# Expert layers on blocks of 256 and 128 rows instead of 256 rows alone, with a fourth load buffer and an earlier release of the down product's bank

**Profile.** How to read it: one execution, slowest core, us unless ns; L and a number is a source line. 1 busy time by engine, 2 the same in 40 slices (tenths; PEclk the granted TensorE clock), 3 DMA queues, 4 the chain that set the end, 5 groups by cost and what they waited for, 6 DMA issues and landing times. The chain is left out here.

```text
span 2580.2 us, 44176 instructions
## 1 busy us (share of the span) xinstructions
PE 2345.7 (91%) x15048; PEld 1786.2 (69%) x15048; DVE 2234.6 (87%) x4680; ACT 1657.2 (64%) x2873; POOL 1497.4 (58%) x1073
## 2 busy tenths in 40 slices
PE   6995699848999999999999999999999999949995
PEld 3553588725777777777777777777777777638884
DVE  6766577769999999999999999999999999847776
ACT  2464333346777777788778778787778887724333
POOL 0145344416666666667668766666876766643443
PEclk8997899968999999999999999999999999969997
DMA  8721566464453445344322333232422342015665
GB/s 206 214 71 41 157 190 186 146 171 99 107 124 83 102 104 126 83 98 100 92 61 70 85 89 77 61 77 67 108 68 61 77 93 61 9 59 177 192 189 176
DMA packets 171280, 281.10 MB, mean 109 GB/s; under 512 B 33292, under 2 KB 124818, under 8 KB 171056
## 3 DMA queue, kind: packets, MB, share of 16 engines
q1 hardware_dynamic: 161392, 259.31, 39.5%
q0 software_dynamic: 9664, 18.97, 2.1%
HBM read 118.15 MB, written 63.31 MB: 70 GB/s over the span
## 5 line engine op out<-in xcount | busy, mean ns | idle before, releaser
L2334 POOL TENSOR_TENSOR b_prob<-b_prob,b_weight 128x1024 f32<-128x1024 f32 x512 | 958.9, 1905 | 505.4 <-DVE b_weight L2292 504.3
L2262 DVE TENSOR_REDUCE b_bmax<-b_score 128x16 f32<-128x1024 f32 x512 | 620.7, 1212 | 43.7 <-PE b_score L2113 28.8
L2214 ACT ACTIVATE b_prob<-b_score,b_neg_m 128x1024 f32<-128x1024 f32 x512 | 582.1, 1137 | 77.5 <-DVE b_neg_m L2270 75.9
L2249 DVE TENSOR_REDUCE b_bsum<-b_prob 128x16 f32<-128x1024 f32 x512 | 605.6, 1202 | 0.0
L2199 ACT ACTIVATE b_pT<-b_turn 128x512 f32<-128x512 f32 x1024 | 560.7, 609 | 62.7 <-PE b_turn L2126 54.1
L2126 PE MATMUL b_turn<-ident,b_prob 128*128 128x128 f32 x4096 | 532.0, 273 | 3.8 <-ACT b_pT L2199 3.8
L2126 PEld LDWEIGHTS b_turn<-ident,b_prob 128*128 128x128 f32 x4096 | 479.1, 141 | 74.8 <-ACT b_pT L2199 4.0
L2113 PE MATMUL b_score<-b_KH,b_QS 128*128 128x512 f32 x1024 | 478.1, 467 | 16.8 <-ACT b_prob L2214 14.7
L2093 PE MATMUL b_acc<-b_pT,b_V 128*64 128x256 f32 x4096 | 470.3, 382 | 0.0
L2113 PE MATMUL b_score<-b_KL,b_QS 128*128 128x512 f32 x1024 | 405.2, 396 | 0.0
L2093 PEld LDWEIGHTS b_acc<-b_pT,b_V 128*64 128x64 f32 x4096 | 282.5, 137 | 150.9 <-issue 21.3
(11 more groups left out here) (310 smaller groups left out, 2968.2 us busy)
## 6 DMA issues: line engine op xcount, KB each, us to landing
f_e_w<-f_weights SPq DMA_DIRECT2D x78, 776.0 KB
f_sorted<-zeros SPq DMA_DIRECT2D x172, 193.5 KB, 5.3
b_KH<-b_k_high SPq DMA_DIRECT2D x128, 256.0 KB
b_KL<-b_k_low SPq DMA_DIRECT2D x128, 256.0 KB
b_QS<-b_q_high SPq DMA_DIRECT2D x64, 256.0 KB, 3.8
b_QS<-b_q_low SPq DMA_DIRECT2D x64, 256.0 KB, 4.8
b_hb<-b_hT SPq DMA_DIRECT2D x31, 512.0 KB
f_e_z<-f_sorted SPq DMA_DIRECT2D x78, 129.0 KB
```

The costliest lines, as they stand in the source:

```text
L2214: act.activation(prob[r % 4][k][:], score[k % 2][:], ACT.Exp, bias=neg_m[r % 2][:, k:k + 1]).then_inc(prob_ready, 1)
L2249: dve.tensor_reduce(bsum[r % 2][:, k, :], prob[r % 4][k][:].rearrange("p (n c) -> p n c", c=KV_BLOCK), AX, ALU.add).then_inc(sum_ready, 1)
L2262: maxima = chain.mark(dve.tensor_reduce(bmax[r % 2][:, k, :], score[k % 2][:].rearrange("p (n c) -> p n c", c=KV_BLOCK), AX, ALU.max))
L2334: pool.tensor_tensor(tile, tile, weight[r % 2][:, k, :].unsqueeze(2).to_broadcast([P, NB, KV_BLOCK]), ALU.mult).then_inc(scaled, 1)
```

**Old kernel.**

- median of 3 runs: 2585.88 us (2584.54 to 2587.15)
- profiled execution, its own time: 2582.26 us
- its span in the trace: 2580.2 us
- TensorE busy: 2345.7 us (91%)
- VectorE busy: 2234.6 us (87%)
- ScalarE busy: 1657.2 us (64%)
- GpSimd busy: 1497.4 us (58%)
- first expert stage, first up product to last down product: 277.4 us to 511.3 us
- second expert stage: 2318.5 us to 2551.5 us
- loads of weights in both: 78, of 776.0 KB in the page's account

**Reference program.**

```python
def _expert(x, g, b, W1, b1, W2, b2, Wo, bo):
    x = _layernorm(x, g, b)
    x1 = x @ W1 + b1                       # 128 -> 512
    x2 = jnp.clip(x @ W2 + b2, -20.0, 20.0)
    hidden = jnp.clip(x1 * (x2 * jax.nn.sigmoid(x2)), -10000.0, 10000.0)
    return jnp.clip(hidden @ Wo + bo, -10000.0, 10000.0)
...
xf = _layernorm(x.reshape(-1, Dd), ln_g, ln_b)
scores, idx = jax.lax.top_k(xf @ router_w, 2)
gate = jax.nn.softmax(scores, axis=-1)
gates_e = jnp.zeros((N, E), xf.dtype).at[jnp.arange(N)[:, None], idx].add(gate)
out = sum over e of gates_e[:, e] * _expert(xf, ...e)
```

**Patch.** The 39 blocks of 256 rows become 31 of 256 and 9 of 128, 40 in all, in a fixed mixed order: a small one after every three or four full ones, and a small one last. The table gives the full blocks as before; a new class `SmallBlocks` computes expert and place of the small ones on VectorE at the start of the expert stage. Operations on a small block take 128 rows. Weights, bias and rows have four buffers instead of three, and the loads of weights are issued two blocks ahead; in the start of a stage the first block's weights are loaded ahead of its rows. The down product waits for a new signal, `py_taken`, given when the bias is added and before the clamp. In VectorE's order of a block the product of chunk 0 now comes ahead of the clip of chunk 1, and the finish of an earlier block ahead of the copy of the row numbers.

```diff
-ROWS = 256
-BLOCKS = (2 * BATCH * SEQ - EXPERTS) // ROWS + EXPERTS
+PAIRED = 2 * BATCH * SEQ
+ROWS, SMALL = 256, 128
 MOST = BATCH * SEQ // ROWS
+UNITS_AT_MOST = (PAIRED - EXPERTS) // SMALL + EXPERTS
+FULL_BLOCKS = PAIRED // ROWS - 1
+SMALL_BLOCKS = max(UNITS_AT_MOST - 2 * FULL_BLOCKS, EXPERTS)
+BLOCKS = FULL_BLOCKS + SMALL_BLOCKS
 PLACES = EXPERTS * MOST + 1
 UP, BIAS, DOWN = 0, 2 * HIDDEN, 2 * HIDDEN + 4 * HC
 WIDE = DOWN + HC * D
...
+class SmallBlocks:
+
+
+    N_CONSTS = 3
+
+    def __init__(self, sb, sem, plan):
+        E8 = EXPERTS
+        self.plan = plan
+        self.number, self.owner, self.at = (sb("small_" + n, [P, SMALL_BLOCKS])[:] for n in ("number", "owner", "at"))
+        self.origin, self.step = (sb("small_" + n, [P, E8])[:] for n in ("origin", "step"))
+        self.full_ends, self.small_ends, self.base = (sb("small_" + n, [P, E8 + 1])[:] for n in ("full_ends", "small_ends", "base"))
+        self.ended, self.steps = (sb("small_" + n, [P, SMALL_BLOCKS, E8])[:] for n in ("ended", "steps"))
+        self.consts, self.ready = sem("small_consts"), sem("small_ready")
+
...
+    def vector(self, dve, chain):
+
+        E8, blocks, ends = EXPERTS, self.plan.blocks, self.plan.ends
+        link, tt, ts, stt = chain.link, dve.tensor_tensor, dve.tensor_scalar, dve.scalar_tensor_tensor
+        full, small = self.full_ends[:, 1:E8 + 1], self.small_ends[:, 1:E8 + 1]
+        base = self.base[:, 0:E8]
+        dve.memset(self.full_ends[:, 0:1], 0.0)
+        dve.memset(self.small_ends[:, 0:1], 0.0)
+        dve.tensor_tensor(small, ends[:, 0:E8], ends[:, E8:2 * E8], ALU.add)
+        link(ts(full, ends[:, E8:2 * E8], float(FULL_BLOCKS), None, ALU.min))
+        link(stt(small, full, -2.0, small, ALU.mult, ALU.add))
+        dve.wait_ge(self.consts, self.N_CONSTS)
+        link(tt(base, full, self.full_ends[:, 0:E8], ALU.subtract))
+        link(stt(base, base, 2.0, self.small_ends[:, 0:E8], ALU.mult, ALU.subtract))
+        link(tt(base, base, self.origin, ALU.add))
+        link(tt(self.step, self.base[:, 1:E8 + 1], base, ALU.subtract))
+        most = [P, SMALL_BLOCKS, E8]
+        link(tt(self.ended, small.unsqueeze(1).to_broadcast(most), self.number.unsqueeze(2).to_broadcast(most), ALU.is_le))
+        link(dve.tensor_reduce(self.owner, self.ended, AX, ALU.add))
+        link(tt(self.steps, self.ended, self.step.unsqueeze(1).to_broadcast(most), ALU.mult))
+        link(dve.tensor_reduce(self.at, self.steps, AX, ALU.add))
+        link(tt(self.at, self.at, self.number, ALU.add))
+        ts(blocks[:, 0, FULL_BLOCKS:BLOCKS], self.owner, float(E8 - 1), None, ALU.min).then_inc(self.ready, 1)
+        ts(blocks[:, 1, FULL_BLOCKS:BLOCKS], self.at, self.base[:, 0:1], float(2 * (PLACES - 1)), ALU.add, ALU.min).then_inc(self.ready, 1)
+
+    def known(self, eng):
+        eng.wait_ge(self.ready, 2)
...
+def block_tiles():
+
+
+    tiles = []
+    for s in range(SMALL_BLOCKS):
+        fulls = -(-FULL_BLOCKS * (s + 1) // SMALL_BLOCKS) + (FULL_BLOCKS * s // -SMALL_BLOCKS)
+        tiles += [ROWS // P] * fulls + [SMALL // P]
+    return tiles
+
+
 class ExpertSems:
 
-    DEEP = 3
+    DEEP, LOADS_DEEP = 3, 4
 
     def __init__(self, sem):
...
 
     QB = ROWS // P
-    DEEP = ExpertSems.DEEP
+    DEEP, AHEAD = ExpertSems.DEEP, ExpertSems.LOADS_DEEP
...
+        tiles = block_tiles()
+        assert len(tiles) == BLOCKS and tiles.count(QB) == FULL_BLOCKS
+        full = [n == QB for n in tiles]
+        entry = [full[0:t].count(True) if full[t] else FULL_BLOCKS + full[0:t].count(False) for t in range(BLOCKS)]
...
-                def step(j, t, i):
-
-                    nxt, ahead = (i + 1) % DEEP, (i + 2) % DEEP
-                    e = expert(t + 1) if t + 1 < BLOCKS else None
-                    at = place(t + 2) if t + 2 < BLOCKS else None
-                    if t + 1 < BLOCKS:
-                        if t >= 2:
-                            sp.wait_ge(down_done, blocks_before + t - 1)
-                        load_weights(nxt, e)
-                    if t + 2 < BLOCKS:
-                        if t >= 1:
-                            sp.wait_ge(turned, blocks_before + t)
-                        if t >= 2:
-                            sp.wait_ge(y_ready, blocks_before + t - 1)
-                        elif t == 1:
-                            sp.wait_ge(x1_taken, chunks_before + 2)
-                        load_rows(ahead, at)
-                    if t + 1 < BLOCKS:
-                        if t + 2 >= BLOCKS:
-                            sp.wait_ge(y_ready, blocks_before + t - 1)
-                        load_bias(nxt, e)
-
-                e, at = expert(0), [place(i) for i in range(2)]
-                load_rows(0, at[0])
+                    if t == full.index(False):
+                        small.known(sp)
+                    return sp.value_load(blocks[0:1, 1, bass.ds(entry[t], 1)], min_val=0, max_val=(PLACES if full[t] else 2 * PLACES) - 1)
+
+                def load_weights(t, e):
+                    sp.dma_start(weights[t % AHEAD][:], folded.weights[bass.ds(e * P, P), :]).then_inc(w_loaded[t % AHEAD], 16)
+
+                def load_rows(t, at):
+                    if full[t]:
+                        mine, src = z[t % AHEAD][:], by_full[bass.ds(at, 1), :, :, :].rearrange("a p q d -> (a p) q d")
+                    else:
+                        mine, src = z[t % AHEAD][:, 0, :], by_small[bass.ds(at, 1), :, :].rearrange("a p d -> (a p) d")
+                    sp.dma_start(mine, src).then_inc(z_loaded[t % AHEAD], 16)
+
+                def load_bias(t, e):
+                    sp.dma_start(bo[t % AHEAD][:], w["L0_ffn_bo"][bass.ds(e, 1), :].rearrange("a d -> (a d)").partition_broadcast(P))\
+                      .then_inc(bo_loaded[t % AHEAD], 16)
+
+                def step(t, i):
+
+                    nxt = t + 2
+                    if nxt == BLOCKS or nxt == BLOCKS + 1:
+                        return
+                    e, at = expert(nxt), place(nxt)
+                    if nxt >= AHEAD:
+                        sp.wait_ge(down_done, blocks_before + nxt - AHEAD + 1)
+                    load_weights(nxt, e)
+                    if nxt >= AHEAD:
+                        sp.wait_ge(turned, blocks_before + nxt - AHEAD + 1)
+                    if nxt == AHEAD:
+                        sp.wait_ge(x1_taken, chunks_before + 2)
+                    if nxt > AHEAD:
+                        sp.wait_ge(y_ready, blocks_before + nxt - AHEAD)
+                    load_rows(nxt, at)
+                    if nxt >= AHEAD:
+                        sp.wait_ge(y_ready, blocks_before + nxt - AHEAD + 1)
+                    load_bias(nxt, e)
+
+                e = expert(0)
                 load_weights(0, e)
-                load_rows(1, at[1])
+                load_rows(0, place(0))
+                load_rows(1, place(1))
                 load_bias(0, e)
+                e = expert(1)
+                load_weights(1, e)
+                load_bias(1, e)
                 every(step)
...
-                    pe.matmul(p2[deep][:, 0:ROWS], up_w(i, 1, c), zT[i][:], start=True, stop=True).then_inc(x2_done, 1)
-                    pe.matmul(p1[deep][:, 0:ROWS], up_w(i, 0, c), zT[i][:], start=True, stop=True).then_inc(up_done, 1)
+                    pe.matmul(p2[deep][:, 0:rows_of[t]], up_w(t, 1, c), zT[i][:, 0:rows_of[t]], start=True, stop=True).then_inc(x2_done, 1)
+                    pe.matmul(p1[deep][:, 0:rows_of[t]], up_w(t, 0, c), zT[i][:, 0:rows_of[t]], start=True, stop=True).then_inc(up_done, 1)
...
                         pe.wait_ge(back_ready, blocks_before + t + 1)
                         if t >= 1:
-                            pe.wait_ge(y_ready, blocks_before + t)
+                            pe.wait_ge(py_taken, blocks_before + t)
...
-                def step(j, t, i):
-                    pe.wait_ge(w_loaded[i], loads_before + 16 * (j + 1))
+                def step(t, i):
+                    landed(pe, w_loaded, t)
                     pe.wait_ge(zT_ready, blocks_before + t + 1)
                     up(t, i, 0)
                     if t + 1 < BLOCKS:
-                        turn_rows(j + (i + 1) // DEEP, t + 1, (i + 1) % DEEP)
+                        turn_rows(t + 1)
                     up(t, i, 1)
                     up(t, i, 2)
                     up(t, i, 3)
-                    for q in range(QB):
-                        if t >= 1:
+                    if t >= 1:
+                        for q in range(tiles[t - 1]):
                             down(t - 1, (i - 1) % DEEP, q)
...
                     if t >= DEEP:
-                        dve.wait_ge(stored[i], 16 * QB * j)
-                    chain.link(dve.tensor_tensor(y[i][:], py[:, 0:ROWS].rearrange("p (q d) -> p q d", d=D),
-                                                 bo[i][:].unsqueeze(1).to_broadcast([P, QB, D]), ALU.add))
```

(105 more changed lines are left out.)

105 lines of the change are left out of this document (48 added, 57 removed).

**Estimate beforehand.** The prediction took TensorE, busy 204.23 of 210 us, to bound the expert stages. Its terms, 12.5 + 9 - 1, gave 20.5 us a stage, 41 us for both: 2545 us, range 2528 to 2564.

**After the run.** Change in run time: -1.8%.

| | before | after |
|---|---|---|
| median | 2585.86 us (2584.54 to 2587.15) | 2539.03 us (2537.03 to 2541.51) |
| span of the profiled execution | 2580.2 us | 2536.1 us |
| first expert stage, first up product to the first load of the stage behind it | 277.40 to 517.21, 239.8 us | 278.04 to 493.02, 215.0 us |
| second expert stage, the same | 2318.47 to 2557.37, 238.9 us | 2294.28 to 2513.18, 218.9 us |

The ratio is 0.982, with a 95% interval of 0.9804 to 0.9836: 46.8 us less.

What follows compares the result with a forecast made beforehand.

Steps and rivals of the forecast that it cites:

- The small blocks: Expert stages: nine small blocks at an estimated 3.8 us, 34.2 in all, replace eight of 5.84, gaining 12.5 us a stage.
- The period of a full block: TensorE's wait for VectorE's chunk 0 product: new order and earlier bank release cut 5.84 to about 5.55 us, 9 a stage.
- The loads, a term put at nothing: Weight loads in expert stages: loads two blocks ahead cover small blocks, but gain nothing by themselves.
- The start: Start of each expert stage: longer table and reordered start cost about 1 us; the small blocks' table mostly runs hidden.
- The way to the other side: VectorE: small blocks last 5.8 us, nine cost 52 against 46.7, Silu wait keeps the stall; about 2597 us; slower 0.03.

**Why the sum of the prediction held, and what it had wrong.**

**The main cause.** The time fell by 46.8 us, from 2585.86 to 2539.03 us, where 2545 us was forecast, because TensorE, which bounds the expert stages, has less to do in them and waits less: in 190 us of the first stage its weight loads stood idle 2.9 us for VectorE's products, where it was 14.7 before. Two terms carry it. Nine blocks of 128 rows at 3.72 us each replace eight of 256 at 5.84 us, 46.7 - 33.5 = 13.2 us in each of two stages. And each of the 31 full blocks that stay lasts 5.46 instead of 5.84 us, 11.8 us a stage. That is 50 us for both stages, by blocks without a late load. Late loads change it in both kernels: blocks longer than these cost the kernel before 5 us and the changed one 9, nearly all of it ahead of the turning of rows, and the starts of the stages cost 2 us more, which leaves 44; the spans of the two traces differ by 44.1 us.

**The small blocks.** The forecast priced one at 3.8 us, more than half a full one, since VectorE's operations don't halve with the columns and since its order of waits stays. The trace after gives 3.72 us: the clip takes 402 ns for 128 columns against 537 for 256, and TensorE waits for VectorE twice in a small block, 0.27 and 0.25 us. The price held for the changed kernel. With the small blocks alone, and VectorE's order, the signal and the weights' lead as before, a small block added 4.2 us, and the kernel took 28 us less than before (23.5 to 32) where 25 was forecast, 17 by the stages in its one trace. The Trainium skill, "VectorE: DVE Perf Modes", section "The TRN2 errata", says that operations which read SBUF pay a fixed extra cost per instruction, which weighs the less the larger the operand is. The clamp, which reads SBUF and takes 227 ns for 128 columns and 294 for 256, agrees so far as it shows a fixed part, an estimated 160 ns by the line through its two sizes. The clip reads PSUM and has one too, by the same reckoning 267 ns.

**The period of a full block.** The forecast named the wait of TensorE's fourth chunk for VectorE's first product and said that the new order and the earlier signal would remove 0.3 us of 5.84. It was 0.38. With VectorE's order alone put back in the changed kernel a full block took 5.75 us, the fourth chunk's weight load stood idle 0.43 us as before, and the kernel lost about 15 us. With the later signal alone put back full blocks without a late load took up to 5.62 us and the kernel lost 10 us by the lengths of the stages, 6.5 by the ratio of times, which is little more than the noise. The mechanism was right, and the term mis-sized: 9 us a stage was said and 11.8 is what the periods give. At 5.46 us TensorE's matmuls follow each other without a gap, so that nothing of the stall is left.

**The loads, a term put at nothing.** The forecast said that loads two blocks ahead cover the small blocks, and gave them nothing by themselves, as TensorE hardly waited for weights in the trace before. For the kernel as it was that may hold; the longer lead without the rest was not run. As the price of this part of the change it failed. With weights issued one block ahead and all the rest of the change kept, the kernel took 2563.05 us, 16 us more than the changed kernel by the ratio of times and 20 by the lengths of the stages. The trace before showed the waits at a period of 5.84 us and without small blocks, and even there seven blocks began 0.2 to 0.8 us late, at the point where TensorE first needs their weights (most of it is not laid to a load by the profile, so that the weights' part in it is not shown). In two windows, 355 us together, TensorE's matmuls waited for weights 0.6 us in the kernel before, 5.1 us with the new order and signal alone, 7.6 us with the small blocks alone, 12.7 us with both, and not at all with both and the longer lead. The shorter and the smaller blocks each make weights late, and the two add up.

A gain can thus be lost again to a load. With weights one block ahead, the new order and signal on top of the small blocks were worth 2 us by the medians of two kernels on one chip (2564.74 to 2563.05 us), 8.5 by the stages in one trace of each; with the longer lead the order alone was worth 15 us.

**What the forecast didn't see.** Weights and rows are now issued together, rows last. In the changed kernel rows issued 0.8 us behind 776 KB of weights were waited for until 6.1 us after their issue, and TensorE lost 5.5 us on them in 165 us of the second stage, against 0.8 before. It is not that they were issued late: the kernel before used its rows 2.5 us after their issue, but issued them 3.7 us behind the weights. With the rows issued ahead of the weights, which also brings them 0.6 to 0.9 us forward, and nothing else changed, these waits were gone and the kernel took 2531.08 us, 8 us less by the medians and 10 by the ratios. The Trainium skill, "DMA: Bandwidth & Descriptors", section "Queues, rings and completion order", says that each DMA engine consumes the descriptors of a ring in ring order; by that rule small rows stand behind large weights issued before them on the same queue, and the waits in these kernels agree.

**The start.** About 1 us a stage was forecast for the longer table and the reordered start; from the first load to the first up product the stages took 1.1 and 0.9 us more. VectorE's table for the small blocks, 2.9 us of work, lay hidden in TensorE's wait for the first rows, as forecast. The cost is the order of the first loads: rows issued first were used 2.3 us after their issue, rows issued 1.1 us behind the weights 3.8 us after it.

**Why the sum came out all the same.** The gain of the blocks and of the shorter period was under-priced at 43 us against some 50, the 5 us of late loads in the kernel before were not counted as a gain, and the cost of the rows behind the weights, 8 to 10 us, was left out. That these misses have opposite signs is luck, and without the last the forecast would have been 14 us too high instead of 6. The lead of the loads is not a further term of the sum but a condition of it: without it the change is worth 30 us, not 47. A chance of 0.94 was put on faster. The ratio is 0.982 with its whole interval below 1, so the kernel is faster; a reader who asks for 2% would call it the same, and the forecast's own 2545 us, 1.6% less, as well.

**The way to the other side** was a small block as long on VectorE as a full one, 5.8 us, and a stall that stays while VectorE waits for Silu. Neither is there: a small block added 3.72 us, and VectorE's product of chunk 0 ended 0.1 us ahead of the weight load that needs its bank.

**What stays open.** The small blocks' own share is known only to 23.5 to 32 us by the times, while one trace of that kernel shows stages only 16.6 us shorter than in the kernel before's, taken on another occasion; the executions that were profiled explain 7 us of that, the rest is open. Whether rows issued earlier but still behind the weights would be in time was not run. And the shares don't add: 28 us for the blocks alone and 22 for the order and signal alone sum to 50, while both together with weights one block ahead gave 30. The waits for weights, 12.7 us in the two windows against 7.6 for the blocks alone, are only a part of the missing 20.

**What to carry to other kernels.**

A stall that is removed, or a block that is made smaller, shortens the time in which loads were hidden: before a load's lead is called ample, hold its issue-to-use time against the period that the change will bring, not the present one. Where an engine that works in program order feeds a bottleneck, as VectorE does TensorE here, put the operation that frees the bottleneck's buffer ahead of work that only prepares the next step. And issue the small transfer that is needed first ahead of the large one; here that swap was worth 8 to 10 us.

**What the runs showed of the hardware.**

Halving the columns of a VectorE operation saved much less than half of it: 537 to 402 ns for a clip from PSUM, 294 to 227 ns for a clamp in SBUF. TensorE's weight loads take 190 ns for an up product on either size of block, while its matmuls of 256 and 128 columns follow each other at 0.22 and 0.12 us, so that on TensorE alone a small block costs about half. Rows of 129 KB issued 0.8 us behind 776 KB of weights on one queue were waited for until 6.1 us after their issue; issued 0.6 us ahead of them (2360.30 against 2360.88) they were not waited for in either window, and issued 3.7 us behind them they were in time 2.5 us after their issue. TensorE was shown 97% busy while 0.38 of 5.84 us a block could be taken away with its work the same. The same kernel before took 2585.86, 2588.78 and 2591.75 us on the three occasions on which it was run beside others, so that differences of a few us are read only within one chip, by ratio.
